# Values of the last 20 keys of every sequence, made once for six sequences at a time

## The chip, the cores and the metric

The kernel runs on one core of a Trainium2 chip. The metric is the device time of one execution in microseconds (us). Three runs of the kernel before took 3094.14, 3099.05 and 3100.45 us; the median is 3099.05 us.

## The reference

A decoder layer on 16 sequences of 56 tokens, width 512, in float32: a causal self-attention, then a cross-attention, then a routed mixture of 64 small experts, each on a layer norm of its input and with a residual. The change touches the cross-attention alone:

```python
hidden_states = jnp.concatenate([context, latents], axis=1)      # (16, 1500 + 56, 512)
q = (latents @ Wq).reshape(b, q_len, 4, 8, 128)
k = (hidden_states @ Wk).reshape(b, kv_len, 4, 128)
v = (hidden_states @ Wv).reshape(b, kv_len, 4, 128)
scores = jnp.einsum('bqhgd,bkhd->bhgqk', q, k) / math.sqrt(128)
attn = jax.nn.softmax(scores, axis=-1)
out = jnp.einsum('bhgqk,bkhd->bqhgd', attn, v) @ Wo
```

Each sequence has 1556 keys: 1500 of its context, then its own 56 tokens. The last 20 keys are its last 20 tokens.

## The kernel before, in words

Four stages follow each other with a barrier between them: self-attention, query projection, cross-attention, output projection with experts. Every float32 product is made of three matmuls in a rounded type (`mm3`, L84): each operand is split into a high part (rounded, by ScalarE) and a low part (the rest, by VectorE or GpSimd), and high by high, high by low and low by high are added up in PSUM on lines L86, L87 and L88.

**Query projection** (L517). TensorE goes through 16 pairs of heads; a head takes two column halves of 448 tokens with 12 matmuls each. ScalarE rounds the finished queries and the next weights, GpSimd makes the low weights, VectorE the low queries, and ScalarE's queue stores both. Beside the last pairs the engines prepare the next stage: ScalarE rounds the key and value weights (L611) and the first sequence's context (L605, 16 pieces), VectorE takes the low weights (L641) and eight low pieces of context (L647), GpSimd the other eight. VectorE's last two steps are the low queries of the last pair (L633). The stage ends when the last store has landed.

**Cross-attention** (L694). One loop over the sequences; each has four periods j = 0..3, one for each key/value head. Keys lie in 13 chunks: 12 of 128 and one of 20 (`CW`, L51). In what follows a period has two phases on TensorE:
- the *score phase*: for each chunk c, `weighted(j, c)` (three matmuls of 448 columns: values by softmax weights of the head before) and `scores(j, c-1)` (three matmuls of 448 columns). The last `weighted` has only the 20 keys on the contraction side.
- after it, in even periods the *value phase* (`values`, L1080): for each of the 13 chunks 12 matmuls of 256 columns make the values of two heads, two chunks to a PSUM bank n (7 banks' worth, the last with the 20 keys alone); in odd periods the *key phase* (`keys`, L1069). Four small groups of transposes for the softmax's maximum and sum stand between their pieces.

Every engine works through a list in a fixed order that the code writes out; the engines meet through semaphores that count steps (`need`, L91). PSUM banks are used in turn (`kv_bank`, L686): `scores(j, 0)` of an odd period needs the bank that value pair n = 5 was in, so ScalarE's high part (L852) and VectorE's low part (L951) of that pair must be done; `scores(j, 1)` waits in the same way for pair n = 6. In a value phase ScalarE also does the exponentials (L865) and the high weights (L873), and in period 2 the rounding of the next sequence's context (L842, 4 pieces after the first and 4 after the second exponential). High weights are made for pairs of chunks; pair 6 is the chunk of 20 keys.

Of the kernel before, what the change touches and what calls it, by code (L numbers as in the profile page):

```python
# [500 lines left out]

class Split:
# [14 lines left out]
def query_projection(nc, xn2T, w_q, q_dram, split, w_k, w_v, ctx_dram):  # L517
# [4 lines left out]
    with ExitStack() as ctx:  # L522
# [22 lines left out]

# [34 lines left out]
        def _(act):  # L580
# [35 lines left out]
            next_ctx((2, 3))  # L616
            two_heads(NP - 1, False)
            for k in range(2):
                act.wait_ge(stored[k], 32 * (NP + 1))

        @block.vector
        def _(dve):
# [21 lines left out]
            for n in range(2 * DC, 4 * DC):  # L644
# [3 lines left out]
                                        split.c_hi[:, c, group_cols(g)].bitcast(F32), ALU.subtract).then_inc(late_lo, 1)  # L648
            low_queries(NP - 1)

        @block.tensor
        def _(pe):
            pe.wait_ge(x_lo, DC)
            with pe.Fori(0, NP) as i:
# [9 lines left out]


NJ = KVH
NK, NV = 2 * NG, (NCH + 1) // 2
# [4 lines left out]
NPAIRS = (NCH + 1) // 2  # L672
PAIRS = [range(2 * p, min(2 * p + 2, NCH)) for p in range(NPAIRS)]
# [20 lines left out]
def cross_attention(nc, split, ident, ctx_dram, xn2T, q_dram, oT_dram):  # L694
# [6 lines left out]
    with ExitStack() as stack:  # L701
# [8 lines left out]
        vhi = m.sb("v_hi", [P, NCH, WC], F32R)  # L710
        vlo = m.sb("v_lo", [P, NCH, WC], F32R)
# [15 lines left out]
        raw_in = [m.sem(f"ctx_in{r}") for r in range(2)]  # L727
        c_hi, c_lo = m.sem("ctx_hi"), m.sem("ctx_lo")
# [16 lines left out]
        TAIL = (NB - 1, 1)  # L745

        def pair_slots(p):
            return slice(2 * (p % RING), 2 * (p % RING) + len(PAIRS[p]))

# [6 lines left out]
        def _(sp):  # L756
# [5 lines left out]
            def load(seq, g):  # L762
                w, r = min(GW[g], S_CTX - g * GROUP), g % 2
                sp.dma_start(craw[:, r, :, 0:w], ctx_dram[seq, :, :, g * GROUP:g * GROUP + w]).then_inc(raw_in[r], 16)
                if g == NG - 1:
                    sp.dma_start(craw[:, r, :, w:w + T], xn2T[:, :, bass.ds(seq * T, T)]).then_inc(raw_in[r], 16)

# [29 lines left out]
            queries(0, 0)  # L797
# [758 lines left out]
```

## Time and profile before

| | |
|---|---|
| median of three runs | 3099.05 us |
| profiled execution | 3099.89 us, of which the instructions span 3098.1 us |
| granted TensorE clock, mean | 0.983 of full speed |
| query projection on TensorE | 275.6 to 433.1 us |
| cross-attention on TensorE | 445.6 to 2798.6 us |

The profile is one execution. TensorE (PE) is busy 95% of the span; its weight loads (PEld) have a row of their own. Matmuls overlap, so the duration of one is longer than its share of the time: the time that a matmul takes in a stream is read from the distance between the starts of two neighbours. "idle before <-X" is the idle time of an engine before an instruction and what ended it.

### The profile page before, as it was taken

What the parts mean: (1) busy time and instruction counts of PE and PEld (TensorE: products, weight loads), DVE (VectorE), ACT (ScalarE), POOL (GpSimd) and SP (SyncE); (2) the same over time, 40 slices, a digit from 0 to 9 for tenths busy, and PEclk for the clock granted to TensorE, in tenths of its full rate; (3) what the DMA queues carried; (4) which work ended last, traced back from release to release, by engine and by line L of the source; (5) the groups of instructions that cost most, each with busy time, mean ns of one, the idle gap of its engine ahead of it and who ended that gap; (6) DMA issues with size and microseconds to landing.
All of it is one profiled execution on the core that took longest, in us unless ns stands there. A gap on an engine that the chain in (4) does not pass through costs nothing. (4 is left out here: it accounts for less than half of the span.)

```text
span 3098.1 us, 54346 instructions
## 1 busy us (share of the span) xinstructions
PE 2952.3 (95%) x17542; PEld 2673.0 (86%) x17542; DVE 2124.4 (69%) x2680; ACT 1710.4 (55%) x2672; POOL 1569.0 (51%) x1161
## 2 busy tenths in 40 slices
PE   7996989999999999999999999999999999988978
PEld 6775979998999999999999999999899999976866
DVE  4552237877877787778778777877787777882334
ACT  2332236656666666657666656666666666662321
POOL 0002224646575755647575746575656657552230
PEclk9997999999999999999999999999999999998989
DMA  1105650202021111111120202021211111004521
GB/s 59 36 24 203 242 183 16 60 19 61 20 69 31 49 40 40 40 40 40 49 60 19 61 19 61 19 62 30 57 40 40 40 40 40 19 16 144 195 72 42
DMA packets 277156, 185.14 MB, mean 60 GB/s; under 512 B 216944, under 2 KB 248160, under 8 KB 275760
## 3 DMA queue, kind: packets, MB, share of 16 engines
q1 hardware_dynamic: 262656, 147.46, 17.3%
q10 hardware_dynamic: 13440, 31.20, 2.7%
q8 instruction: 158, 2.59, 0.3%
q0 software_dynamic: 816, 3.19, 0.3%
q14 instruction: 86, 0.70, 0.1%
HBM read 128.60 MB, written 49.55 MB: 58 GB/s over the span
## 5 line engine op out<-in xcount | busy, mean ns | idle before, releaser
L821 POOL TENSOR_TENSOR ca_keysum<-ca_keysum,ca_weights 128x448 f32<-128x448 f32 (+1 forms) x704 | 1111.3, 1579 | 59.7
L986 DVE TENSOR_TENSOR ca_weights_lo<-ca_weights,ca_weights_hi 128x896 fp32r<-128x896 f32 (+1 forms) x448 | 611.8, 1372 | 59.6 <-ACT ca_weights_hi L873 59.4
L859 ACT ACTIVATE ca_weights<-ca_bank 128x448 f32<-128x448 f32 (+1 forms) x832 | 443.0, 542 | 303.3 <-PE ca_bank L88 276.8
L960 DVE TENSOR_TENSOR ca_keymax<-ca_bank,ca_keymax 128x448 f32<-128x448 f32 (+1 forms) x704 | 436.6, 620 | 154.9 <-ACT ca_weights L859 138.9
L86 PE MATMUL ca_bank<-split_w_hi,split_ctx_hi 128*128 128x256 f32 (+1 forms) x1664 | 475.3, 286 | 1.4 <-DVE ca_keymax L960 1.4
L971 DVE TENSOR_TENSOR ca_weights<-ca_weights,ca_max_wide 128x1792 f32<-128x1792 f32 (+1 forms) x256 | 419.2, 1659 | 77.8 <-PE ca_max_wide L1128 77.8
L88 PE MATMUL ca_bank<-split_w_hi,split_ctx_lo 128*128 128x256 f32 (+1 forms) x1664 | 466.5, 280 | 0.0
L87 PE MATMUL ca_bank<-split_w_lo,split_ctx_hi 128*128 128x256 f32 (+1 forms) x1664 | 465.5, 280 | 0.0
L873 ACT ACTIVATE ca_weights_hi<-ca_weights 128x896 fp32r<-128x896 f32 (+1 forms) x448 | 401.7, 897 | 115.2 <-PE ca_out L88 91.6
L818 POOL TENSOR_TENSOR ca_keysum<-ca_weights 128x448 f32<-128x448 f32 x64 | 74.3, 1161 | 675.7 <-ACT ca_weights L865 675.7
L86 PE MATMUL ca_bank<-split_ctx_hi,split_w_hi 128*128 128x384 f32 (+1 forms) x1024 | 355.8, 347 | 12.5 <-DMA ca_ident<-ident 12.5
L865 ACT ACTIVATE ca_weights<-ca_weights 128x1792 f32<-128x1792 f32 (+1 forms) x256 | 354.3, 1410 | 5.0 <-DVE ca_weights L971 4.9
L88 PE MATMUL ca_bank<-split_ctx_hi,split_w_lo 128*128 128x384 f32 (+1 forms) x1024 | 348.6, 340 | 0.0
L87 PE MATMUL ca_bank<-split_ctx_lo,split_w_hi 128*128 128x384 f32 (+1 forms) x1024 | 348.1, 340 | 0.0
L809 POOL TENSOR_TENSOR split_ctx_lo<-split_ctx_raw,split_ctx_hi 128x384 fp32r<-128x384 f32 (+1 forms) x240 | 239.9, 1031 | 200.8 <-ACT split_ctx_hi L842 200.8
L86 PE MATMUL ca_out<-ca_weights_hi,ca_v_hi 128*128 128x448 f32 (+1 forms) x832 | 312.6, 376 | 20.1 <-issue 10.7
L86 PE MATMUL ca_bank<-ca_q_hi,ca_k_hi 128*128 128x448 f32 (+1 forms) x832 | 311.6, 375 | 10.0 <-DVE ca_v_lo L951 8.6
L86 PEld LDWEIGHTS ca_bank<-split_w_hi,split_ctx_hi 128*128 128x128 f32 (+1 forms) x1664 | 301.6, 181 | 7.0 <-DVE ca_keymax L960 1.9
L88 PE MATMUL ca_bank<-ca_q_hi,ca_k_lo 128*128 128x448 f32 (+1 forms) x832 | 305.3, 367 | 0.0
L87 PEld LDWEIGHTS ca_bank<-split_w_lo,split_ctx_hi 128*128 128x128 f32 (+1 forms) x1664 | 302.6, 182 | 3.0
L87 PE MATMUL ca_out<-ca_weights_lo,ca_v_hi 128*128 128x448 f32 (+1 forms) x832 | 304.8, 366 | 0.0
L87 PE MATMUL ca_bank<-ca_q_lo,ca_k_hi 128*128 128x448 f32 (+1 forms) x832 | 304.6, 366 | 0.0
(167 smaller groups left out, 5461.5 us busy)
## 6 DMA issues: line engine op xcount, KB each, us to landing
split_ctx_raw<-ctx SPq DMA_DIRECT2D x45, 768.0 KB, 5.7
q<-qp_q_stage_hi ACTq DMA_DIRECT2D x32, 448.0 KB, 2.5
q<-qp_q_stage_lo ACTq DMA_DIRECT2D x32, 448.0 KB, 2.6
ca_q_hi<-q SPq DMA_DIRECT2D x64, 224.0 KB, 3.5
ca_q_lo<-q SPq DMA_DIRECT2D x64, 224.0 KB, 3.7
oT<-ca_out_stage SPq DMA_DIRECT2D x64, 224.0 KB, 2.8
oe_o_raw<-oT SPq DMA_DIRECT2D x32, 448.0 KB, 3.5
split_ctx_raw<-ctx SPq DMA_DIRECT2D x15, 696.0 KB, 4.6
```

Of the source, the lines that this page charges most:

```text
L86: nc.tensor.matmul(out, a[0], b[0], start=start, stop=False)
L87: nc.tensor.matmul(out, a[0], b[1], start=False, stop=False)
L88: return nc.tensor.matmul(out, a[1], b[0], start=False, stop=stop)
L809: nc.gpsimd.tensor_tensor(clo[:, c, s], craw[:, g % 2, c, 0:GW[g]], chi[:, c, s].bitcast(F32), ALU.subtract).then_inc(c_lo, 1)
L818: nc.gpsimd.tensor_tensor(su[:], pr[:, 0], pr[:, 1], ALU.add).then_inc(sum_ok, 1)
L821: nc.gpsimd.tensor_tensor(su[0:w], su[0:w], pr[0:w, c], ALU.add).then_inc(sum_ok, 1)
L859: nc.scalar.activation(pr[0:w, c], bank[0:w, c % NBANK, 0:NQ], ACT.Copy).then_inc(s_out, 1)
L865: nc.scalar.activation(pr[0:w, c0:c1], pr[0:w, c0:c1], ACT.Exp).then_inc(exp_ok, 1)
L873: nc.scalar.activation(pth[0:w, pair_slots(p)], pr[0:w, c:c + n], ACT.Copy).then_inc(hi_ok, 1)
L960: nc.vector.tensor_tensor(mx[0:w], bank[0:w, c % NBANK, 0:NQ], pr[0:w, 0] if c == 1 else mx[0:w], ALU.max).then_inc(max_ok, 1)
L971: nc.vector.tensor_tensor(pr[0:w, c0:c1], pr[0:w, c0:c1], wide[0:w, 0:NQ].unsqueeze(1).broadcast_to([w, c1 - c0, NQ]), ALU.subtract).then_ ...
L986: nc.vector.tensor_tensor(ptl[0:w, s], pr[0:w, c:c + n], pth[0:w, s].bitcast(F32), ALU.subtract).then_inc(lo_ok, 1)
```

## The change

The values of the last 20 keys leave the loop over the sequences. These keys are tokens, not context, so they are there in the query projection: ScalarE copies the last 20 tokens of all 16 sequences next to each other (`tails`), and before its last pair of heads TensorE makes the values of all four heads for 120 such tokens at a time (six sequences), three groups of 120, 120 and 80 rows with 12 matmuls of 512 columns each, in two PSUM banks of their own. ScalarE and VectorE split them into high and low part, and ScalarE's queue stores them in DRAM (`v_tail`). In the cross-attention SyncE loads a sequence's 20 rows three times, into partitions 0 to 19 (high), 32 to 51 (low) and 64 to 83 (high) of one tile; the partitions between are zero. The weights of the 20 keys are laid out to match (high, high, low), and one matmul over 84 partitions takes the place of the three of `weighted(j, 12)`. Value phases have 12 chunks and pairs n = 0 to 5.

```diff
+TAIL = KEYS - P * (NCH - 1)
+TAIL_ROWS = 32
+TAIL_M = 6 * TAIL
+TAIL_GROUPS = -(-NB * TAIL // TAIL_M)
+TAIL_STACK = 2 * TAIL_ROWS + TAIL
...
 # query projection, ScalarE
             with act.Fori(0, NP - 3) as i:
                 two_heads(i, True)
+            act.wait_ge(x_lo, DC)
+            for k, x in enumerate((xh, xl)):
+                nc.scalar.activation(tails[k].rearrange("p c (b t) -> p c b t", t=TAIL),
+                                     x[:].bitcast(F32).rearrange("p c (b t) -> p c b t", t=T)[:, :, :, T - TAIL:T],
+                                     ACT.Copy).then_inc(tails_ok, 1)
             act.wait_ge(next_w_in, 32)
...
             next_ctx((2, 3))
+            for g in range(TAIL_GROUPS):
+                k = g % 2
+                act.wait_ge(t_ps, g + 1)
+                if g >= 2:
+                    act.wait_ge(t_out[k], 32)
+                rows = tail_rows(g)
+                nc.scalar.activation(th[0:rows, k], tb[0:rows, k], ACT.Copy).then_inc(t_hi, 1)
+                for part, (staged, tile) in enumerate(((t_hi, th), (t_lo, tl))):
+                    act.wait_ge(staged, g + 1)
+                    act.dma_start(vt_dram[part, g * TAIL_M:g * TAIL_M + rows], tile[0:rows, k].bitcast(F32)).then_inc(t_out[k], 16)
             two_heads(NP - 1, False)
...
 # query projection, VectorE, after the low parts of the context
+            for g in range(TAIL_GROUPS):
+                dve.wait_ge(t_hi, g + 1)
+                if g >= 2:
+                    dve.wait_ge(t_out[g % 2], 32)
+                k, rows = g % 2, tail_rows(g)
+                nc.vector.tensor_tensor(tl[0:rows, k], tb[0:rows, k], th[0:rows, k].bitcast(F32), ALU.subtract).then_inc(t_lo, 1)
             low_queries(NP - 1)
...
 # query projection, TensorE
+            with pe.Fori(0, NP - 1) as i:
+                two_heads(i)
+            pe.wait_ge(tails_ok, 2)
+            pe.wait_ge(next_w_lo, 2)
+            for g in range(TAIL_GROUPS):
+                if g >= 2:
+                    pe.wait_ge(t_lo, g - 1)
+                a, rows = slice(g * TAIL_M, min((g + 1) * TAIL_M, NB * TAIL)), tail_rows(g)
+                for c in range(DC):
+                    last = mm3(nc, tb[0:rows, g % 2], (tails[0][:, c, a], tails[1][:, c, a]),
+                               (split.w_hi[:, 1, c], split.w_lo[:, 1, c]), start=(c == 0), stop=(c == DC - 1))
+                last.then_inc(t_ps, 1)
+            two_heads(NP - 1)
...
-NK, NV = 2 * NG, (NCH + 1) // 2
+NK, NV = 2 * NG, (NCH - 1) // 2
...
 # cross-attention, SyncE, in period 0 after the store
+                need(sp, pv_ok, unit, CHUNKS, 0)
+                sp.nop().then_inc(issue, 1)
+                for row, part in enumerate((0, 1, 0)):
+                    sp.dma_start(vtail[row * TAIL_ROWS:row * TAIL_ROWS + TAIL].bitcast(F32),
+                                 vt_dram[part, bass.ds(seq * TAIL, TAIL)]).then_inc(vt_in, 16)
...
 # cross-attention, ScalarE, high weights of pair 6
+                if p == NPAIRS - 1:
+                    need(act, pv_ok, unit, CHUNKS, j * NCH)
+                    for row in range(2):
+                        nc.scalar.activation(ptail[row * TAIL_ROWS:row * TAIL_ROWS + TAIL], pr[0:TAIL, c], ACT.Copy).then_inc(hi_ok, 1)
...
 # cross-attention, VectorE, low weights of pair 6
+                    row = 2 * TAIL_ROWS
+                    nc.vector.tensor_tensor(ptail[row:row + TAIL], pr[0:TAIL, c], ptail[0:TAIL].bitcast(F32),
+                                            ALU.subtract).then_inc(lo_ok, 1)
...
 # cross-attention, TensorE, weighted
+                if c == NCH - 1:
+                    if j == 1:
+                        need(pe, vt_in, unit, 48, 48)
+                    s = slice((j - 1) % NJ * HD2, ((j - 1) % NJ + 1) * HD2)
+                    nc.tensor.matmul(acc[:, h, 0:NQ], vtail[0:TAIL_STACK, s], ptail[0:TAIL_STACK],
+                                     start=False, stop=True).then_inc(pv_ok, 1)
...
-                for n in range(NK if j % 2 else NCH):
+                for n in range(NK if j % 2 else NCH - 1):
                     if j % 2 == 0:
                         values(unit, j, n)
```

GpSimd also sets the two tail tiles to zero once at the start of the cross-attention.

Three places show how the lists of instructions move. The first is TensorE at the end of a score phase, where `ca_out` is the sum of values by weights and `ca_bank` a chunk of scores; before:

```order
L88 MATMUL ca_bank<-ca_q_hi,ca_k_lo 128x448
L86 MATMUL ca_out<-ca_weights_hi,ca_v_hi 128x448
L87 MATMUL ca_out<-ca_weights_lo,ca_v_hi 128x448
L88 MATMUL ca_out<-ca_weights_hi,ca_v_lo 128x448
L86 MATMUL ca_bank<-ca_q_hi,ca_k_hi 128x448
```

and now:

```order
L86 MATMUL ca_bank<-ca_q_hi,ca_k_hi 128x448
L87 MATMUL ca_bank<-ca_q_lo,ca_k_hi 128x448
L88 MATMUL ca_bank<-ca_q_hi,ca_k_lo 128x448
L1198 MATMUL ca_out<-ca_weights_tail,ca_v_tail 128x448
L86 MATMUL ca_bank<-ca_q_hi,ca_k_hi 128x448
```

One matmul stands between scores of chunks 10 and 11 where three stood. The second place is TensorE at the end of a value phase (`ca_bank<-split_w` are values) and the start of the next score phase; before:

```order
L86 MATMUL ca_bank<-split_w_hi,split_ctx_hi 20x256
L87 MATMUL ca_bank<-split_w_lo,split_ctx_hi 20x256
L88 MATMUL ca_bank<-split_w_hi,split_ctx_lo 20x256
L86 MATMUL ca_out<-ca_weights_hi,ca_v_hi 128x448
L87 MATMUL ca_out<-ca_weights_lo,ca_v_hi 128x448
L88 MATMUL ca_out<-ca_weights_hi,ca_v_lo 128x448
L86 MATMUL ca_out<-ca_weights_hi,ca_v_hi 128x448
L87 MATMUL ca_out<-ca_weights_lo,ca_v_hi 128x448
L88 MATMUL ca_out<-ca_weights_hi,ca_v_lo 128x448
L86 MATMUL ca_bank<-ca_q_hi,ca_k_hi 128x448
```

and now:

```order
L86 MATMUL ca_bank<-split_w_hi,split_ctx_hi 128x256
L87 MATMUL ca_bank<-split_w_lo,split_ctx_hi 128x256
L88 MATMUL ca_bank<-split_w_hi,split_ctx_lo 128x256
L86 MATMUL ca_out<-ca_weights_hi,ca_v_hi 128x448
L87 MATMUL ca_out<-ca_weights_lo,ca_v_hi 128x448
L88 MATMUL ca_out<-ca_weights_hi,ca_v_lo 128x448
L86 MATMUL ca_out<-ca_weights_hi,ca_v_hi 128x448
L87 MATMUL ca_out<-ca_weights_lo,ca_v_hi 128x448
L88 MATMUL ca_out<-ca_weights_hi,ca_v_lo 128x448
L86 MATMUL ca_bank<-ca_q_hi,ca_k_hi 128x448
```

The 12 matmuls of the 20 keys, of which the first fence shows the last three, are gone: two `weighted` of three matmuls now follow the last full chunk directly, and then comes the first score, which needs value pair 5. The third place is VectorE at the end of the query projection; before:

```order
L641 TENSOR_TENSOR split_w_lo<-qp_wkv_raw,split_w_hi 128x2048 x2
L633 SCALAR_TENSOR_TENSOR qp_q_stage_lo<-qp_q,qp_q_stage_hi 128x896 x2
L647 TENSOR_TENSOR split_ctx_lo<-qp_ctx_late,split_ctx_hi 128x384 x4
L647 TENSOR_TENSOR split_ctx_lo<-qp_ctx_late,split_ctx_hi 128x404 x4
L633 SCALAR_TENSOR_TENSOR qp_q_stage_lo<-qp_q,qp_q_stage_hi 128x896 x2
```

and now:

```order
L675 TENSOR_TENSOR split_w_lo<-qp_wkv_raw,split_w_hi 128x2048 x2
L667 SCALAR_TENSOR_TENSOR qp_q_stage_lo<-qp_q,qp_q_stage_hi 128x896 x2
L681 TENSOR_TENSOR split_ctx_lo<-qp_ctx_late,split_ctx_hi 128x384 x4
L681 TENSOR_TENSOR split_ctx_lo<-qp_ctx_late,split_ctx_hi 128x404 x4
L688 TENSOR_TENSOR qp_v_tail_lo<-qp_v_tail,qp_v_tail_hi 120x512 x2
L688 TENSOR_TENSOR qp_v_tail_lo<-qp_v_tail,qp_v_tail_hi 80x512
L667 SCALAR_TENSOR_TENSOR qp_q_stage_lo<-qp_q,qp_q_stage_hi 128x896 x2
```

The three low parts of the tail values stand behind all eight low pieces of the context, and ahead of the last pair's low queries. TensorE's third group waits for the first of them.

## Rows read from the trace of the kernel before

**Rows 1.** From the page: busy time of the engines, share of the span, instructions
```profile
PE 2952.3 (95%) x17542; PEld 2673.0 (86%) x17542; DVE 2124.4 (69%) x2680; ACT 1710.4 (55%) x2672; POOL 1569.0 (51%) x1161
```

**Rows 2.** Waits of PE: on whom, us in total, times, longest us
```profile
PE ca_bank L86 <- DVE ca_v_lo L951: 8.6, 14, 0.6
```

**Rows 3.** Timeline of PE: start us, us; 20-key values, then the next score phase
```profile
1001.28 0.28 PE L86 MATMUL ca_bank<-split_w_hi,split_ctx_hi 128*20 128x256 f32 x1
...
1002.67 0.36 PE L86 MATMUL ca_out<-ca_weights_hi,ca_v_hi 128*128 128x448 f32 x1
...
1004.67 0.47 PE L86 MATMUL ca_bank<-ca_q_hi,ca_k_hi 128*128 128x448 f32 x1 [0.62 <-DVE ca_v_lo L951]
1004.98 0.36 PE L87 MATMUL ca_bank<-ca_q_lo,ca_k_hi 128*128 128x448 f32 x1
```

**Rows 4.** Window in that value phase (period 2): us, busy PE, PEld, DVE, ACT, POOL, clock
```profile
989.80:1003.40 13.60, 13.60 (x116) 13.33 (x114) 10.08 (x11) 13.57 (x21) 12.41 (x12) 1.00 0.28 76
```

**Rows 5.** Timeline of DVE before that score: value pairs 5 and 6
```profile
1003.94 1.00 DVE L951 TENSOR_TENSOR ca_v_lo<-ca_bank,ca_v_hi 128x512 fp32r<-128x512 f32 x2
```

**Rows 6.** The same in period 0: pair 5 on DVE, then PE
```profile
1076.17 0.69 DVE L951 TENSOR_TENSOR ca_v_lo<-ca_bank,ca_v_hi 128x512 fp32r<-128x512 f32 x1 [0.64 <-ACT ca_v_hi L852]
...
1076.73 0.36 PE L86 MATMUL ca_out<-ca_weights_hi,ca_v_hi 128*128 128x448 f32 x1
...
1077.96 0.36 PE L86 MATMUL ca_bank<-ca_q_hi,ca_k_hi 128*128 128x448 f32 x1
```

**Rows 7.** Timeline of PE and PEld: weighted values of the 20 keys, between two scores
```profile
1017.38 0.37 PE L88 MATMUL ca_bank<-ca_q_hi,ca_k_lo 128*128 128x448 f32 x1
...
1017.67 0.18 PEld L86 LDWEIGHTS ca_out<-ca_weights_hi,ca_v_hi 20*128 20x128 f32 x1 [0.31 <-issue]
1017.68 0.46 PE L86 MATMUL ca_out<-ca_weights_hi,ca_v_hi 20*128 20x448 f32 x1
...
1018.79 0.37 PE L87 MATMUL ca_bank<-ca_q_lo,ca_k_hi 128*128 128x448 f32 x1
```

**Rows 8.** Timeline: transposes over 112 partitions behind a matmul over 128
```profile
1024.28 0.34 PE L88 MATMUL ca_bank<-split_ctx_hi,split_w_lo 128*128 128x384 f32 x1
1024.28 0.50 PEld L1128 LDWEIGHTS ca_max_wide<-ca_ident,ca_rowmax 112*128 112x128 f32 x4
1024.45 0.55 PE L1128 MATMUL ca_max_wide<-ca_ident,ca_rowmax 112*128 112x112 f32 x4
```

**Rows 9.** Timeline: the end of the query projection
```profile
411.82 1.29 POOL L572 TENSOR_TENSOR qp_w_lo<-qp_w_raw,qp_w_hi 128x512 fp32r<-128x512 f32 x1 [5.03 <-ACT qp_w_hi L596]
...
413.51 0.36 PE L86 MATMUL qp_q<-qp_xn_hi,qp_w_hi 128*128 128x448 f32 x1
...
423.23 0.37 PE L86 MATMUL qp_q<-qp_xn_hi,qp_w_hi 128*128 128x448 f32 x1
...
436.67 1.08 DVE L633 SCALAR_TENSOR_TENSOR qp_q_stage_lo<-qp_q,qp_q_stage_hi 128x896 fp32r<-128x896 f32 x1
...
438.22 0.92 ACT L592 ACTIVATE qp_q_stage_hi<-qp_q 128x896 fp32r<-128x896 f32 x1 [8.03 <-DVE qp_q_stage_lo L633]
```

**Rows 10.** Groups by form on ACT: busy us, mean ns of one | idle before
```profile
L611 ACT ACTIVATE split_w_hi<-qp_wkv_raw 128x2048 fp32r<-128x2048 f32 x2 | 3.7, 1906 | 1.3 <-DVE qp_q_stage_lo L633 1.3
...
L873 ACT ACTIVATE ca_weights_hi<-ca_weights 20x448 fp32r<-20x448 f32 x64 | 36.8, 575 | 3.0 <-PE ca_out L88 0.3
```

**Rows 11.** Windows, columns as in rows 4: three at the lower clock, one of 512-column matmuls
```profile
445.60:449.60 4.00, 4.00 (x13) 4.00 (x14) 0.00 (x0) 0.00 (x0) 0.00 (x0) 0.50 1.10 227
...
26.30:29.80 3.50, 3.07 (x10) 1.53 (x8) 2.47 (x5) 1.31 (x3) 0.00 (x0) 0.51 0.00 0
...
2770.70:2784.30 13.60, 6.56 (x22) 5.43 (x23) 11.29 (x11) 9.03 (x8) 8.22 (x5) 0.50 0.08 17
...
2830.00:2930.00 100.00, 100.00 (x443) 82.81 (x442) 30.42 (x21) 30.98 (x42) 27.30 (x21) 1.00 0.58 194
```

**Rows 12.** Timeline of PE in the self-attention: a pause ahead of the second of these windows
```profile
24.95 1.01 PE L439 MATMUL sa_scores<-sa_k_blockdiag,sa_qT 128*112 128x448 f32 x2 [1.89 <-DVE sa_qT L315]
```

More of the change, by code:

```diff
@@ L540, in query_projection @@
         stored = [m.sem(f"stored{k}") for k in range(2)]
+        tails = [raw[:, :, k * NB * TAIL:(k + 1) * NB * TAIL].bitcast(F32R) for k in range(2)]
+        tails_ok = m.sem("tail_tokens")
+        t_ps, t_hi, t_lo = (m.sem(n) for n in ("v_tail_ps", "v_tail_hi", "v_tail_lo"))
+        t_out = [m.sem(f"v_tail_stored{k}") for k in range(2)]
         next_w_in, next_c_in = m.sem("next_w_in"), m.sem("next_ctx_in")
@@ L619, in _ @@
                 act.wait_ge(stored[k], 32 * (NP + 1))
+                act.wait_ge(t_out[k], 32 * len(range(k, TAIL_GROUPS, 2)))
         @block.vector
@@ L652, in _, with two_heads @@
         def _(pe):
-            pe.wait_ge(x_lo, DC)
-            with pe.Fori(0, NP) as i:
+            def two_heads(i):
                 for k in range(2):
@@ L709, in cross_attention @@
         klo = m.sb("k_lo", [P, 2, KEYS], F32R)
-        vhi = m.sb("v_hi", [P, NCH, WC], F32R)
-        vlo = m.sb("v_lo", [P, NCH, WC], F32R)
+        vhi = m.sb("v_hi", [P, NCH - 1, WC], F32R)
+        vlo = m.sb("v_lo", [P, NCH - 1, WC], F32R)
+        vtail = m.sb("v_tail", [P, D], F32R)
+        ptail = m.sb("weights_tail", [P, NQ], F32R)
         pr = m.sb("weights", [P, NCH, NQ])
@@ L789, in run @@
                         store(unit, j)
+                    if j == 0:
+                        tail_values(unit)
                     if j == 2 and not last:
@@ L839, in high_ctx @@
                 need(act, raw_in[g % 2], unit, per, per if g >= 2 else 16)
-                need(act, kv_ps, unit, KV_BATCH, KV_FROM[3] + group_chunks(g)[-1] // 2 + 1)
+                need(act, kv_ps, unit, KV_BATCH, KV_FROM[3] + min(group_chunks(g)[-1] // 2 + 1, NV))
                 for c in range(DC):
@@ L982, in low_weights @@
             def low_weights(unit, j, p):
-                c, n = PAIRS[p][0], len(PAIRS[p])
-                w, s = CW[c], pair_slots(p)
-                need(dve, hi_ok, unit, NJ * NPAIRS, j * NPAIRS + p + 1)
-                nc.vector.tensor_tensor(ptl[0:w, s], pr[0:w, c:c + n], pth[0:w, s].bitcast(F32), ALU.subtract).then_inc(lo_ok, 1)
+                c = 2 * p
+                if p == NPAIRS - 1:
+                    need(dve, hi_ok, unit, NJ * NHI, (j + 1) * NHI)
+                    row = 2 * TAIL_ROWS
+                    nc.vector.tensor_tensor(ptail[row:row + TAIL], pr[0:TAIL, c], ptail[0:TAIL].bitcast(F32),
+                                            ALU.subtract).then_inc(lo_ok, 1)
+                else:
+                    s = pair_slots(p)
+                    need(dve, hi_ok, unit, NJ * NHI, j * NHI + p + 1)
+                    nc.vector.tensor_tensor(ptl[:, s], pr[:, c:c + 2], pth[:, s].bitcast(F32), ALU.subtract).then_inc(lo_ok, 1)
             def divide(unit, j):
@@ L1054, in _ @@
             for p in range(RING, NPAIRS):
-                low_weights(TAIL, -1, p)
-            row_sum(TAIL, 0)
-            divide(TAIL, 0)
+                low_weights(LAST, -1, p)
+            row_sum(LAST, 0)
+            divide(LAST, 0)
         @block.tensor
@@ L1179, in _ @@
             for c in range(NCH):
-                weighted(TAIL, 0, c)
-            turn_sum(TAIL, 0)
-            wide_sum(TAIL, 0)
+                weighted(LAST, 0, c)
+            turn_sum(LAST, 0)
+            wide_sum(LAST, 0)
 def output_and_experts(nc, ident, x1, oT_dram, w_o, w_er, w_eb, out):
@@ L1549 @@
     mats = {k: nc.dram_tensor(k, v.shape, mybir.dt.float32, kind="ExternalInput").ap() for k, v in lay.items()}
-    for name, shape in (("x1", (NTOK, D)), ("xn2T", (P, DC, NTOK)), ("q", (2, P, H2, NTOK)), ("oT", (P, H2, NTOK))):
+    for name, shape in (("x1", (NTOK, D)), ("xn2T", (P, DC, NTOK)), ("q", (2, P, H2, NTOK)),
+                        ("v_tail", (2, NB * TAIL, D)), ("oT", (P, H2, NTOK))):
         mats[name] = nc.dram_tensor(name, shape, mybir.dt.float32, kind="Internal").ap()
```

77 lines of the change are left out of this document (45 added, 32 removed).

## Prediction

> **What bounds the kernel.** I read the page first: TensorE is busy 95% of the span, the next engine 69% [rows 1]. So time is TensorE's, and an instruction taken from it is worth its share of the stream, except where TensorE then arrives early at a wait. The list of its waits came next, because it says where that happens. The one that matters here is the first score of an odd period waiting for VectorE's low part of a value pair: 14 times, at most 0.6 us [rows 2]. Then I read the timeline around the three places that the change touches, start by start: the end of the value phases [rows 3 to 6], the 20-key chunk in the score phases [rows 7], and the end of the query projection [rows 9]. The reader is to see that the same cut is worth different amounts in periods 0 and 2, and that the new work in the query projection lands behind an engine that is late already.
>
> **Value phases.** The 12 matmuls of the 20 keys start at 1001.28 and the next instruction at 1002.67 [rows 3]: 1.39 us, twice per sequence, 32 times in all. In which of them is it gained?
>
> Period 2. After the value phase two `weighted` of three matmuls run, 1.23 us at the distance of rows 6 (1076.73 to 1077.96). So TensorE could have started the score at 1002.67 + 1.23 = 1003.90; it started at 1004.67 [rows 3], because VectorE's pair 5 began only at 1003.94 [rows 5]. Start to start that is 0.73 us. What made VectorE late is ScalarE, which is busy 13.57 of the 13.60 us before [rows 4] with exponentials, high parts and the next context; none of this gets shorter ahead of pair 5. TensorE will come 1.39 us earlier and wait 1.39 us longer, with an idle time of 0.62 + 1.39 = 2.0 us. Gain 0, in the 15 sequences that round a next context. The other bound is the full 1.39, 21 us in all, if ScalarE's chain moved with TensorE; with ScalarE full I take 0.
>
> Period 0. ScalarE has no context to round, and VectorE idled 0.64 us before pair 5, which began at 1076.17 [rows 6]. By the 0.73 us above the score may start at 1076.90. TensorE would arrive at 1077.96 - 1.39 = 1076.57. It waits 0.33 us, and a matmul whose weights could not be loaded ahead has 0.31 us to the next start instead of 0.20 (1004.67 to 1004.98) [rows 3], so 0.1 more. Gain 1.39 - 0.43 = 0.96 us, in 16 sequences and in period 2 of the last one (no next context): 17 x 0.96 = **16.3 us**. What is late next is the pair-5 chain TensorE, ScalarE, VectorE, TensorE.
>
> ScalarE's and VectorE's steps on pair 6 go as well; they stood behind pair 5, beside TensorE's stream, and are worth nothing. `scores(j, 1)` no longer waits for pair 6, but for pair 1, long done.
>
> **Score phases.** From the last matmul of one score (1017.38) to the second of the next (1018.79) it is 1.41 us [rows 7]. Five steps of 1.23 / 6 = 0.205 us [rows 6] would be 1.02; so 0.39 us are pauses at the 20-row matmuls. The row shows why: their weight load does not run beside the matmul before, it starts at 1017.67, with the matmul itself, after 0.31 us of idle loader. What does one matmul over 84 partitions cost? No row has one. The nearest below is this one of 20 partitions: with all four pauses kept, two matmuls are saved, 0.41 us. The nearest above has 112: its loads start at 1024.28, beside the matmul over 128, and the first follows after 0.17 us, the usual distance of that 384-column stream [rows 8]; no pause. 84 is nearer to 112 (28 rows) than to 20 (64), so I take no pause: 1.41 less three steps of 0.205 is 0.80 us saved. The phases run without another wait of TensorE up to this place, so it counts in full 63 times; the 64th, at the end of the stage, lies in a tail that waits for GpSimd's sum. 63 x 0.80 = **50.4 us**; with the pauses kept 63 x 0.41 = 25.8.
>
> The Trainium skill, TensorEngine Tiling (Array Packing), section Key Properties, has a rule for this: a change of the tiling mode empties TensorE, while a change of the tile within a mode does not, and its modes have 128, 64 or 32 rows. By it 20 rows are in another mode than their neighbours and 84 are in the same, and the saving is the 50.4 above; a reading in which any smaller row count counts as a change gives 25.8. Rows 7 and 8 agree with it at 20 and at 112 rows.
>
> ScalarE copies the high weights of the 20 keys twice: one more of 0.575 us per head [rows 10]. It stands in the middle of the score phase, and ScalarE is busy 55% overall [rows 1], waiting for each score; five banks lie between. I cost it at 0; if nothing hid it, 64 x 0.575 = 37 us. The wait for the 20 rows from DRAM comes in period 1, a whole value phase after their load was issued: 0. On SyncE that load stands ahead of period 2's queries only. GpSimd's zeroing falls before its first work of the stage: 0.
>
> **The query projection.** Step by step, from rows 9.
> - ScalarE's two copies of the tokens are 128 x 1280 each; at 1906 ns for 2048 [rows 10] an estimate of 1.2 us each, 2.4 together. They stand ahead of the work that leads to the low weights ending at 411.82 + 1.29 = 413.11, of which TensorE has need at 413.51. Slack 0.4, so TensorE is late by 2.0, say 2.1 with the signal.
> - TensorE reaches the tails at 423.23 + 2.1 = 425.3. Groups 1 and 2 are 24 matmuls of 512 columns at 100/443 = 0.226 us [rows 11]: 5.4, to 430.7. Group 3 waits for VectorE's first low part.
> - That stands behind the eight low pieces of context, which ended at 436.67 and now, as ScalarE starts their high parts 2.1 later, at 438.8; with 0.69 for a 512-wide low part [rows 6], 439.5.
> - TensorE has then been idle almost 9 us. In this trace such a pause ends at the lower level, 1.2 GHz, and 4.0 us of work pass before 2.4 is back; there 13 matmuls of 384 columns take 4.00 us, so one of 512 takes 0.41 [rows 11]. Group 3: 4.0 us for nearly 10, 0.5 for the rest, to 444.0.
> - The last pair of heads takes 9.72 (413.51 to 423.23): 453.8. ScalarE takes the last queries 0.2 later, at 454.0, where it was 438.22. Everything behind is as before.
>
> Cost 454.0 - 438.2 = **15.8 us**. From below: if group 3 did not wait, TensorE would be at the end 2.1 + 36 x 0.226 = 10.2 later than before, and of that 4.9 lay in the wait that VectorE causes now (from its end at 433.1 to 438.0): 5.3. From above, all of group 3 and four more microseconds at the lower clock: 19.
>
> **Sum.** 16.3 + 50.4 - 15.8 = 50.9 us. The profiled execution took 3099.89 us, 1.8 around a span of 3098.1; it becomes 3049.0. The median of the runs is 0.84 below the profiled one: 3048.1.
>
> **Rivals.**
> 1. *The 84-row matmul pauses like the 20-row one.* For it: the same pattern of a smaller contraction between full ones [rows 7]. Against: rows 8. Gain 16.3 + 25.8 - 15.8 = 26.3: 3072.8. Chance 0.13.
> 2. *The longer pause in period 2 lowers the clock.* 2.0 us of idle time in each of 15 sequences, where 0.62 stood. For it: in the self-attention a pause of 1.89 us stood shortly before a stretch at 0.51 [rows 12, 11]. Against: that engine's work around it was thin, here it is dense on both sides. Half of each slow stretch is lost. At the shortest stretch, 3.5 us, 15 x 1.75 = 26 us go, and it is 3074: chance 0.07. It turns the sign from 50.9 / 15 = 3.4 us lost per sequence, a stretch of 6.8 us; at the 13.6 us of rows 11 it is 15 x 6.8 = 102 lost: 3150, **slower**. Chance 0.05. The Trainium skill, TensorE: Matmul & The Clock Gate, section Loop structure matters more than you think, names long waits between matmuls as what takes the clock down; rows 11 agree for pauses of several microseconds, and no row here has 2 us amid dense work.
> 3. *ScalarE's second copy is not hidden*, and scores wait for it: 37 lost, 3085. Against: ScalarE waits for TensorE in that phase, not the other way. Chance 0.04.
> 4. *More is gained*: group 3 does not wait (10.5 less cost, 3038), or period 2 moves with TensorE (up to 21 more, 3027). Chance 0.07, almost all of it for the first.
>
> **Numbers.** My forecast has 0.64: 3048.1, on its own within 3041 to 3055. The range, 3036 to 3080, takes in rivals 1, the mild form of 2 and the first of 4. About 6 us, 0.2%, is what a measurement here tells from no change. Slower: the hard form of 2 and a little for what I do not see, 0.06; within 0.2%: 0.03, a middle form of 2; faster 0.91.
>
> **What would show it.** Score phases 0.80 us shorter say that 84 rows do not pause; 0.41 says rival 1. First scores of period 3 that wait 2.0 us for VectorE's low values, and of period 1 that wait 0.3, show the two halves of the value cut. A wait of TensorE of nearly 9 us ahead of the third group, and the cross-attention's first matmul near 461 instead of 445.6, show the query projection. A granted clock below 1 inside the cross-attention's loop would make the prediction wrong, and so would a wait of the 84-row matmul for its weights or its 20 rows.

## The result, and the profile after

The changed kernel took 3062.97 us (median of 4 runs, 3060.94 to 3066.52) against 3099.29 before: a ratio of 0.9887, interval 0.987 to 0.9904. It is 36 us faster, where 51 were forecast. The profiled execution took 3066.52 us, 33.4 less than the profiled one of before, and is the slowest of its four runs. All rows below are of single profiled executions.

The page, engine by engine as in [rows 1]:

```profile
PE 2892.5 (94%) x17066; PEld 2640.4 (86%) x17066; DVE 2160.0 (70%) x2651; ACT 1735.7 (57%) x2709; POOL 1579.0 (52%) x1163
```

TensorE has 476 matmuls less, but its busy time fell by 60 us and the span by only 33.

The waits of TensorE (on whom, us in total, times, longest us) answer to [rows 2]:

```profile
PE ca_bank L86 <- DVE ca_v_lo L1029: 31.9, 28, 2.0
...
PE qp_v_tail L86 <- DVE qp_v_tail_lo L688: 8.4, 1, 8.4
...
PE ca_bank L86 <- DVE ca_keymax L1038: 3.8, 11, 1.2
```

The timeline of TensorE at the head of period 3, then of period 1 (start us, us; idle time and who ended it in brackets), answers to [rows 3, 6]:

```profile
1009.74 0.37 PE L88 MATMUL ca_out<-ca_weights_hi,ca_v_lo 128*128 128x448 f32 x1
1012.11 0.48 PE L86 MATMUL ca_bank<-ca_q_hi,ca_k_hi 128*128 128x448 f32 x1 [2.00 <-DVE ca_v_lo L1029]
...
1083.28 0.37 PE L88 MATMUL ca_out<-ca_weights_hi,ca_v_lo 128*128 128x448 f32 x1
1083.92 0.47 PE L86 MATMUL ca_bank<-ca_q_hi,ca_k_hi 128*128 128x448 f32 x1 [0.27 <-DVE ca_v_lo L1029]
```

The two pauses have the forecast lengths, 2.0 and 0.3 us. What follows the long one was forecast as unlikely. Windows of 4 us behind it, one for each of the 15 sequences, five of them shown (us, busy PE, granted clock, DMA share, GB/s):

```profile
585.79:589.79 4.00, 3.67 (x11) 0.62 1.01 266
727.59:731.59 4.00, 3.82 (x19) 1.00 1.02 263
868.97:872.97 4.00, 3.82 (x12) 0.64 1.04 268
1011.93:1015.93 4.00, 3.83 (x13) 0.69 1.01 265
1154.65:1158.65 4.00, 3.82 (x19) 1.00 1.00 264
```

In ten of the fifteen the granted clock is below 1: 3.4 us at the lower level, 1.2 GHz, and 11 to 13 matmuls where 19 pass otherwise. Such a stretch is called a fall below. A phase so hit lasts 19.3 us from its first weighted matmul to the first key matmul, the others 17.7. Ten times 1.6 us are 16 us.

The 84-row matmul, which answers to [rows 7]:

```profile
1026.38 0.37 PE L88 MATMUL ca_bank<-ca_q_hi,ca_k_lo 128*128 128x448 f32 x1
1026.58 0.37 PE L1198 MATMUL ca_out<-ca_weights_tail,ca_v_tail 84*128 84x448 f32 x1
1026.79 0.36 PE L86 MATMUL ca_bank<-ca_q_hi,ca_k_hi 128*128 128x448 f32 x1
1026.99 0.36 PE L87 MATMUL ca_bank<-ca_q_lo,ca_k_hi 128*128 128x448 f32 x1
```

Every step is 0.20 or 0.21 us: no pause. From the L88 to the second matmul of the next score it is 0.61 us, 0.80 less than the 1.41 of before.

The end of the query projection, on TensorE and VectorE, answers to [rows 9]:

```profile
415.83 0.53 PE L86 MATMUL qp_q<-qp_xn_hi,qp_w_hi 128*128 128x448 f32 x1 [1.79 <-POOL qp_w_lo L590]
...
427.23 0.40 PE L86 MATMUL qp_v_tail<-split_w_hi,qp_xn_raw 128*120 128x512 f32 x1
...
430.45 10.19 DVE L681 TENSOR_TENSOR split_ctx_lo<-qp_ctx_late,split_ctx_hi 128x384 fp32r<-128x384 f32 x8 [0.98 <-ACT split_ctx_hi L623]
440.57 0.68 DVE L688 TENSOR_TENSOR qp_v_tail_lo<-qp_v_tail,qp_v_tail_hi 120x512 fp32r<-120x512 f32 x1
...
441.30 0.71 PE L86 MATMUL qp_v_tail<-split_w_hi,qp_xn_raw 128*80 128x512 f32 x1 [8.36 <-DVE qp_v_tail_lo L688]
...
466.03 0.69 PE L86 MATMUL ca_bank<-split_ctx_hi,split_w_hi 128*128 128x384 f32 x1 [9.30 <-DMA ca_ident<-ident]
```

And windows behind its two waits (busy PE, PEld, DVE, ACT, POOL, then granted clock, DMA share, GB/s):

```profile
416.20:419.50 3.30, 3.30 (x10) 2.97 (x9) 3.02 (x2) 2.28 (x6) 1.28 (x1) 0.50 1.01 339
441.30:446.75 5.45, 5.45 (x13) 3.41 (x14) 0.69 (x1) 0.60 (x2) 0.00 (x0) 0.50 0.47 135
```

The cross-attention starts at 466.03, where it was 445.58: 20.45 us later, not 15.8. This distance differs from execution to execution: seven profiles, of the changed kernel and of six runs below, have the same query projection, and count 15.8 to 20.6 us. From the first matmul of the stage to the first of the cross-attention, which leaves out what happened before the stage, it is 186.5 to 190.1 us (190.1 here), where it was 169.9: 16.6 to 20.2 us more.

### The profile page after: what moved, and what is told of

Same layout as the page of the kernel before. It is cut to its first block and busy times, and to the rows that moved or that the text cites. A ratio compares the mean times of both kernels' runs of the same rounds, so it can differ in the third digit from the quotient of the medians.

```text
span 3064.7 us, 53262 instructions
## 1 busy us (share of the span) xinstructions
PE 2892.5 (94%) x17066; PEld 2640.4 (86%) x17066; DVE 2160.0 (70%) x2651; ACT 1735.7 (57%) x2709; POOL 1579.0 (52%) x1163
## 3 DMA queue, kind: packets, MB, share of 16 engines
q1 hardware_dynamic: 264096, 149.43, 17.6%
## 5 line engine op out<-in xcount | busy, mean ns | idle before, releaser
L1070 DVE TENSOR_TENSOR ca_weights_lo<-ca_weights,ca_weights_hi 128x896 fp32r<-128x896 f32 x384 | 581.8, 1525 | 56.5 <-ACT ca_weights_hi L950 56.0
L86 PE MATMUL ca_bank<-split_w_hi,split_ctx_hi 128*128 128x256 f32 x1536 | 443.0, 288 | 5.2 <-DVE ca_keymax L1038 3.8
L88 PE MATMUL ca_bank<-split_w_hi,split_ctx_lo 128*128 128x256 f32 x1536 | 431.1, 281 | 0.0
L87 PE MATMUL ca_bank<-split_w_lo,split_ctx_hi 128*128 128x256 f32 x1536 | 430.1, 280 | 0.0
L950 ACT ACTIVATE ca_weights_hi<-ca_weights 128x896 fp32r<-128x896 f32 x384 | 364.5, 949 | 104.5 <-PE ca_out L88 88.7
L88 PE MATMUL ca_bank<-split_ctx_hi,split_w_lo 128*128 128x384 f32 (+1 forms) x1024 | 348.7, 341 | 0.0
L87 PE MATMUL ca_bank<-split_ctx_lo,split_w_hi 128*128 128x384 f32 (+1 forms) x1024 | 347.9, 340 | 0.0
L88 PE MATMUL ca_bank<-ca_q_hi,ca_k_lo 128*128 128x448 f32 (+1 forms) x832 | 308.4, 371 | 0.0
L87 PE MATMUL ca_bank<-ca_q_lo,ca_k_hi 128*128 128x448 f32 (+1 forms) x832 | 308.0, 370 | 0.0
L86 PEld LDWEIGHTS ca_bank<-split_w_hi,split_ctx_hi 128*128 128x128 f32 x1536 | 288.9, 188 | 20.0 <-DVE ca_keymax L1038 20.0
L86 PE MATMUL ca_out<-ca_weights_hi,ca_v_hi 128*128 128x448 f32 x768 | 286.4, 373 | 17.1 <-issue 9.9
L87 PEld LDWEIGHTS ca_bank<-split_w_lo,split_ctx_hi 128*128 128x128 f32 x1536 | 290.0, 189 | 0.0
L88 PEld LDWEIGHTS ca_bank<-split_w_hi,split_ctx_lo 128*128 128x128 f32 x1536 | 288.9, 188 | 0.0
```

Of the source, the lines that this page charges most:

```text
L86: nc.tensor.matmul(out, a[0], b[0], start=start, stop=False)
L87: nc.tensor.matmul(out, a[0], b[1], start=False, stop=False)
L88: return nc.tensor.matmul(out, a[1], b[0], start=False, stop=stop)
L950: nc.scalar.activation(pth[:, pair_slots(p)], pr[:, c:c + 2], ACT.Copy).then_inc(hi_ok, 1)
L1070: nc.vector.tensor_tensor(ptl[:, s], pr[:, c:c + 2], pth[:, s].bitcast(F32), ALU.subtract).then_inc(lo_ok, 1)
```

## The experiments

All are edits of the changed kernel, timed in the same way against the kernel before; times are medians of 4 or 5 runs, to be compared with 3063.

**The pause of period 2.** First the work that was taken out is put back where it was worth nothing, in period 2 alone:

```diff
                     if n == 3 and before:
                         wide_sum(unit, j)
+                if j == 2:
+                    kv_free(unit, j, NV)
+                    c = NCH - 1
+                    w, a, s = CW[c], slice(c * P, c * P + CW[c]), slice(j * HD2, (j + 2) * HD2)
+                    for d in range(DC):
+                        mm3(nc, bank[0:w, kv_bank(j, NV), 0:WC], (chi[:, d, a], clo[:, d, a]),
+                            (w_hi[:, 1, d, s], w_lo[:, 1, d, s]), d == 0, d == DC - 1)
```

> The changed kernel, with the 12 matmuls of the last 20 keys put back at the end of the value phase of period 2 only (their output is read by nobody). TensorE gets 16 x 1.39 = 22 us more to do. Theory (TensorE waits 2.0 us there anyway, and this idle time in dense work takes the clock down in about ten of the fifteen sequences, 1.6 us each): the idle time falls back to about 0.6 us, the clock stays at 1 in the loop, and the kernel is faster by some 16 us: 3047. Rival 1 (the clock falls for a reason other than this pause): the falls stay, no change, 3063. Rival 2 (the added work is paid in full): 3083.

3049.28 us (ratio 0.9844, 0.9826 to 0.9863). More work on the bounding engine made the kernel 14 us faster. Its first score of period 3, and the loop's granted clock:

```profile
1008.63 0.47 PE L86 MATMUL ca_bank<-ca_q_hi,ca_k_hi 128*128 128x448 f32 x1 [0.62 <-DVE ca_v_lo L1029]
```

```profile
605.00:2710.00 2105.00, 2076.18 (x12819) 1954.32 (x12818) 1745.58 (x2028) 1417.20 (x2191) 1338.98 (x945) 1.00 0.17 43
```

The pause is 0.62 us again and none of the fifteen windows shows a clock below 1. The value phase of period 2 is 1.38 us longer, the score phase behind it 1.36 shorter than an undisturbed one: the cut itself is worth 0 there, as forecast.

With half of those matmuls (`range(DC // 2)`):

> The changed kernel, with 6 of the 12 matmuls of the last 20 keys put back at the end of the value phase of period 2 only (read by nobody), so that TensorE's pause ahead of the first score of period 3 is about 1.3 us, between the 2.0 us of the changed kernel and the 0.6 us with all 12. Theory (it is the length of this pause that takes the clock down): fewer falls in the loop than the nine to twelve seen with 2.0 us, perhaps none, 3047 to 3057. Rival (any pause above that of the kernel before does it): some ten falls as with 2.0 us, 3063.

3048.44 us (ratio 0.9836, 0.9819 to 0.9852).

```profile
1005.06 0.48 PE L86 MATMUL ca_bank<-ca_q_hi,ca_k_hi 128*128 128x448 f32 x1 [1.30 <-DVE ca_v_lo L1029]
```

At 1.30 us no sequence of fifteen shows a fall; at 2.0 us it is ten in the changed kernel and 7 to 12 in the other profiles with that pause.

Then the pause itself is taken away: ScalarE rounds the second group of the next context at the end of the value phase, and GpSimd takes its low part later to match.

```diff
                             high_weights(unit, j, 1)
-                            if j == 2 and ctx_next:
-                                high_ctx(unit, 1)
...
                         if n == 4:
                             high_weights(unit, j, 2)
+                        if n == 5 and j == 2 and ctx_next:
+                            high_ctx(unit, 1)
...
-                        if j == 2 and not last and part < 2:
-                            low_ctx(unit, part)
+                        if j == 2 and not last and part in (0, 2):
+                            low_ctx(unit, part // 2)
```

> The changed kernel, with ScalarE's rounding of the second group of the next context moved from the middle of the value phase of period 2 to its end, and GpSimd's low part of it behind the sums of eight key chunks. Theory (the 2.0 us pause of TensorE ahead of the first score of period 3 is ScalarE's chain, in which this rounding takes 1.75 us): the pause shrinks to 0.3 to 0.6 us, 1.4 to 1.7 us in each of 15 sequences, 21 to 25 us, and the clock no longer falls, 16 us more: 3022 to 3026. Rival (the rounding then delays the scores' copies or the low parts that the key phase waits for, and the wait only moves there): 3045 to 3063, or slower.

3028.34 us (ratio 0.9773, 0.9757 to 0.9789), 35 us less. Its waits and clock, to be read beside those of the changed kernel:

```profile
PE ca_bank L86 <- DVE ca_v_lo L1029: 12.0, 28, 0.6
```

```profile
605.00:2690.00 2085.00, 2057.11 (x12641) 1936.08 (x12640) 1745.28 (x2026) 1416.44 (x2193) 1342.95 (x945) 1.00 0.17 43
```

20 us of waiting go and so do the falls. The place bound by ScalarE's chain was bound only by the order of that chain.

**The value cut in period 0.** The same 12 matmuls put back in period 0 (`if j == 0`):

> The changed kernel, with the 12 matmuls of the last 20 keys put back at the end of the value phase of period 0 only (their output is read by nobody). Theory (as predicted, TensorE gained 0.96 of their 1.39 us there, 0.43 us went into the wait for VectorE's low part of pair 5): 0.96 x 16 = 15 us lost, 3078, and the clock falls of period 2 stay. Rival 1 (nothing waits, the full 1.39): 22 us, 3085. Rival 2 (period 0 is bound by ScalarE and VectorE as period 2 is): no loss, 3063.

3076.29 us (ratio 0.993, 0.9913 to 0.9947), 13.3 lost, 0.83 per sequence.

```profile
PE ca_bank L86 <- DVE ca_v_lo L1029: 28.0, 14, 2.0
```

The 14 waits of period 1 are gone, those of period 3 stay.

**The stack.** Three matmuls of 20 rows instead of one of 84:

```diff
-                    nc.tensor.matmul(acc[:, h, 0:NQ], vtail[0:TAIL_STACK, s], ptail[0:TAIL_STACK],
-                                     start=False, stop=True).then_inc(pv_ok, 1)
+                    for k in range(3):
+                        last = nc.tensor.matmul(acc[:, h, 0:NQ], vtail[0:TAIL, s], ptail[0:TAIL], start=False, stop=(k == 2))
+                    last.then_inc(pv_ok, 1)
```

> The changed kernel, but the stacked matmul of the last 20 keys is replaced by three matmuls over 20 partitions, in the shape of the kernel before (all three take the high parts, so the low parts are left out of the output). Everything else of the change stays. Theory (two matmuls of 0.205 us and 0.39 us of pauses come back, 0.80 us at 63 places, less what the new wait for the key maximum at the head of the even value phases takes up, 0.2 to 0.45 us at 31 of them): 40 to 50 us lost, 3103 to 3113, and score phases of period 2 near 16.3 us again instead of 15.7. Rival (most of the gain came with the values, the stacking is worth the two matmuls only): 26 us, 3089.

3111.51 us (ratio 1.0043, 1.0029 to 1.0057): 48.5 lost, slower than the kernel before. And three of 84 rows (`TAIL_STACK` for `TAIL`):

> The changed kernel, with the stacked matmul over 84 partitions issued three times in place of once (the output then counts the last 20 keys three times). Theory (84 partitions run without a pause, and a matmul more costs its 0.205 us): 0.41 us at 63 places, 26 us, less the part that the wait for the key maximum takes up: 3080 to 3089, about half of what three matmuls over 20 partitions lose. Rival (any matmul over fewer rows pauses, or the gain lay in the number of matmuls alone): the same loss as with three over 20.

3080.6 us (ratio 0.9941, 0.9925 to 0.9958): 17.6 lost. TensorE in the first and in the second:

```profile
1034.09 0.37 PE L88 MATMUL ca_bank<-ca_q_hi,ca_k_lo 128*128 128x448 f32 x1
1034.39 0.88 PE L1199 MATMUL ca_out<-ca_weights_tail,ca_v_tail 20*128 20x448 f32 x3
...
1035.50 0.37 PE L87 MATMUL ca_bank<-ca_q_lo,ca_k_hi 128*128 128x448 f32 x1
```

```profile
1026.06 0.37 PE L88 MATMUL ca_bank<-ca_q_hi,ca_k_lo 128*128 128x448 f32 x1
1026.26 0.78 PE L1199 MATMUL ca_out<-ca_weights_tail,ca_v_tail 84*128 84x448 f32 x3
...
1027.09 0.36 PE L87 MATMUL ca_bank<-ca_q_lo,ca_k_hi 128*128 128x448 f32 x1
```

From L88 to L87 it is 1.41 us with three of 20 and 1.03, five steps of 0.205, with three of 84. So the row count alone, with the same number of matmuls, costs 0.38 us of pauses; at which count between 20 and 84 they end, no run shows. Both profiles showed 7 falls of the clock where the changed kernel's showed ten, 3 x 1.6 = 5 us that the losses hide: an estimate of 53 and 22 in all, since the falls of the other timed runs are not known. In the profiles, from the first matmul of the cross-attention to its last score phase, the two take 47.6 and 20.8 us longer than the changed kernel, with the 5 us some 52 and 25; the second kernel's query projection was 5 us shorter in its profile.

**The query projection.** Three PSUM banks for the tails, so that group 3 waits for nobody:

```diff
-        tb = m.ps("v_tail", [P, 2, BANK])
+        tb = m.ps("v_tail", [P, 3, BANK])
...
-                if g >= 2:
-                    pe.wait_ge(t_lo, g - 1)
...
-                    last = mm3(nc, tb[0:rows, g % 2], (tails[0][:, c, a], tails[1][:, c, a]),
+                    last = mm3(nc, tb[0:rows, g], (tails[0][:, c, a], tails[1][:, c, a]),
```

> The changed kernel, with three PSUM banks instead of two for the stacked tail values, so that the third group's matmuls need not wait for VectorE's first low part. Theory (the query projection costs 20.5 us, most of it TensorE's 8.4 us pause ahead of group 3 and the half clock after it): the pause goes, the 12 matmuls of group 3 take 0.23 us each instead of 0.43, so about 8.4 + 2.5 = 11 us are gained and the cross-attention's first matmul stands near 455 instead of 466: 3052 against the changed kernel's 3063. Rival (VectorE is late anyway, and the pause only moves behind the last pair of heads): the first matmul stays near 466, 3063.

3058.88 us (ratio 0.987, 0.9853 to 0.9886): 4 us less, not 11. The pause in the stage went, as the theory said:

```profile
413.81 0.48 PE L86 MATMUL qp_q<-qp_xn_hi,qp_w_hi 128*128 128x448 f32 x1 [1.78 <-POOL qp_w_lo L590]
...
430.61 0.40 PE L86 MATMUL qp_v_tail<-split_w_hi,qp_xn_raw 128*80 128x512 f32 x1
...
454.15 0.69 PE L86 MATMUL ca_bank<-split_ctx_hi,split_w_hi 128*128 128x384 f32 x1 [12.26 <-DMA ca_ident<-ident]
```

The pause is gone, and the cross-attention starts 11.9 us earlier. Not all of that is the bank's. The stage itself starts 2.0 us earlier in this execution (its first matmul at 273.93, against 275.93), and its wait of 1.78 us near 414 brings no fall, where the changed kernel's of 1.79 us brought one. From the first matmul of the stage to the first of the cross-attention it is 180.2 us, against 186.5 and 187.2 in the two profiles without the bank that show no such fall either and take the same 9.73 us for a pair of heads (those with three matmuls of 84 rows and with half of the matmuls put back in period 2): by these single profiles the bank is worth 6 to 7 us, not 11. And this profile has 12 falls of the clock in the loop, two more than the changed kernel's: 3.2 us given back. What is left is near the 4 us of the medians; the falls of the other timed runs are not known.

With the token copies moved ahead of ScalarE's loop as well:

```diff
+            act.wait_ge(x_lo, DC)
+            for k, x in enumerate((xh, xl)):
...
             with act.Fori(0, NP - 3) as i:
                 two_heads(i, True)
-            act.wait_ge(x_lo, DC)
-            for k, x in enumerate((xh, xl)):
...
```

> The third PSUM bank again, and ScalarE's two copies of the tail tokens moved ahead of its loop over the heads, where it waits for TensorE. Theory (the copies make TensorE 1.8 us late at 413.7 and so cause the 3.4 us at half clock that follow): besides the 11 us of the third bank 1.8 + 1.7 = 3.5 us are gained, first matmul of the cross-attention near 451.5, 3048. Rival (the clock falls at 416 for another reason, or the copies now delay the first heads by their 2.5 us): no more than the third bank alone gains, 3052 to 3055.

3051.98 us (ratio 0.9851, 0.9834 to 0.9867). The wait near 414 is gone:

```profile
451.99 0.69 PE L86 MATMUL ca_bank<-split_ctx_hi,split_w_hi 128*128 128x384 f32 x1 [12.63 <-DMA ca_ident<-ident]
```

14.0 of the 20.45 us are back, 14.5 were expected. From the stage's first matmul it is 178.5 us, 1.8 less than with the bank alone. That is the wait; the profile with the bank alone had no fall there to lose.

**A better version.** Third bank, early copies and late rounding together:

> The changed kernel with the third PSUM bank, the early token copies and the late rounding of the next context together. Theory (the gains of 11 and 35 us have different places, TensorE's wait in the query projection and its pause in period 2): they add, 3063 - 46 = 3017. Rival (the clock falls, which took back part of the third bank's gain, come back or move): 3028 or more.

3022.37 us (ratio 0.9749, 0.9728 to 0.9771), its runs spread from 3016.1 to 3028.4. Its loop has no falls; the profiled one starts the stacked tails at 429.3, 8 us later than the kernel with the bank and the copies alone, though the two have the same instructions up to there. By the traces 5.4 us of it lie before the query projection (first matmul at 278.92 against 273.54), and most of the rest in its pace: a pair of heads takes 9.92 us in this execution and 9.73 in the other. Three of the seven profiles named above have the 9.92 too; what sets it stays open. Then a third weighted chunk ahead of the first score of odd periods:

```diff
-                    if c >= 1:
-                        scores(unit, j, c - 1)
-                scores(unit, j, NCH - 1)
+                    lead = 1 + j % 2
+                    if c >= lead:
+                        scores(unit, j, c - lead)
+                for c in range(NCH - lead, NCH):
+                    scores(unit, j, c)
```

> The version with the third bank, the early token copies and the late rounding of the next context, and in odd periods TensorE takes three weighted chunks instead of two ahead of the first score. Theory (the pauses left there, 0.4 us in period 1 and 0.6 us in period 3, are the chain through ScalarE and VectorE for pair 5, which three more matmuls of 0.2 us cover): 0.4 to 0.6 us in each of 31 odd periods, 12 to 18 us, 3005 to 3010 against that version's 3022. Rival (the scores, now one chunk later, end with two in a row, and the key maximum is late at the head of the key phase): no gain, 3022 or slower.

3009.01 us (ratio 0.9712, 0.9696 to 0.9728), the fastest measured, 90 us below the kernel before. The wait for the low values is gone from its list; part of it stands at the key maximum instead, as the rival had it (4.4 us, 13 times, without the third chunk):

```profile
PE ca_bank L86 <- DVE ca_keymax L1036: 8.8, 29, 1.1
```

Last, the zeroing:

```diff
+            pool.wait_ge(idn_in, 16)
             nc.gpsimd.memset(vtail[:].bitcast(F32), 0.0).then_inc(zero_ok, 1)
```

> The version with the third bank, the early token copies, the late rounding and three weighted chunks ahead of the first score, with GpSimd's two zeroing steps held back until the identity has landed. Theory (in the kernel before, the identity's load took 1.8 us from issue to landing; with the zeroing beside it it took 3.1 to 4.0 in six kernels, and the cross-attention's first matmul waits for it): the load takes about 1.8 us again, the first matmul stands near 3.6 + 1.8 + 0.2 us behind the last store of the queries instead of 7.2 to 7.4, a gain of 1.7 us, too little for the times: 3007 against 3009. Rival (the load is slow for another reason, such as the stores before it): 3 us or more as before.

3011.08 us (ratio 0.9716, 0.97 to 0.9733), no difference in the times, as was expected of 1.7 us. The load of the identity, for which the cross-attention's first matmul waits (KB, us from issue to landing), before, changed, and here, from three traces:

```profile
ca_ident<-ident SPq DMA_DIRECT2D x1, 64.0 KB, 1.8
```

```profile
ca_ident<-ident SPq DMA_DIRECT2D x1, 64.0 KB, 3.5
```

```profile
ca_ident<-ident SPq DMA_DIRECT2D x1, 64.0 KB, 1.7
```

## Why the prediction was right in sign, and its gain 15 us too high

**Value phases.** Right. Period 0: 0.96 us forecast, 0.83 measured by putting the work back; the wait is 0.44 us from start to start (1083.28 to 1083.92, less a step of 0.20), not 0.33. Period 2: 0 forecast, 0.02 measured, and 0.9 in the last sequence. What the cut did to the clock in period 2 stands below.

**Score phases.** Right. 0.80 us forecast; 0.80 between the rows, about 53 us in all with the correction for the clock, against 50.4. Rival 1 is false: 84 rows do not pause, and the three of 84 show that it is the row count that matters. The rule of the Trainium skill that was weighed there, TensorEngine Tiling (Array Packing), section Key Properties, gave the same 50.4; the pauses at 20 rows and none at 84 agree with it. Part of the difference is a wait that the prediction did not list, for the key maximum: at the transposes behind the first value chunk in the kernel before, at the first value matmul in the changed one. Waits of TensorE from 500 to 2680 us, first before, then after:

```profile
PE ca_max_wide L1123 <- DVE ca_keymax L960: 8.7, 28, 0.5
```

```profile
PE ca_bank L86 <- DVE ca_keymax L1038: 2.4, 9, 0.3
```

6 us of it went.

**ScalarE's second copy.** Right: no engine waited for line 946. Rival 3 is false.

**The query projection.** The cost was put too low: 15.8 us forecast, 20.45 in this profile. The order of events was as written, group 3 behind the eight low pieces of context. One term was wrong in every profile. "GpSimd's zeroing falls before its first work of the stage: 0" leaves out the load of the identity, for which TensorE waits: beside the zeroing it took 3.5 us instead of 1.8 (2.6 to 3.5 in the seven profiles), and with the zeroing held back until it has landed, 1.7.

The rest was longer in this execution, and part of that is chance. Behind the first wait, 1.79 us, the clock falls, 3.4 us at the lower level, some 1.7 lost; the prediction gave a fall only to the long pause. All 12 matmuls of group 3 ran at the lower level at 0.43 us, to 446.5, instead of ten, to 444.0. But of the eight profiles with that first wait (1.6 to 1.8 us) only this one and the one with the late rounding show a fall behind it. The same wait, and the window behind it (columns as in the result), where half of the matmuls were put back in period 2, and the first matmul of the cross-attention with three matmuls of 84 rows:

```profile
415.62 0.47 PE L86 MATMUL qp_q<-qp_xn_hi,qp_w_hi 128*128 128x448 f32 x1 [1.78 <-POOL qp_w_lo L590]
```

```profile
416.00:419.30 3.30, 3.30 (x18) 3.07 (x17) 3.04 (x2) 2.28 (x6) 1.30 (x1) 1.00 1.02 350
```

```profile
461.35 0.69 PE L86 MATMUL ca_bank<-split_ctx_hi,split_w_hi 128*128 128x384 f32 x1 [8.40 <-DMA ca_ident<-ident]
```

In these two profiles group 3 took 4.1 and 4.4 us, where 4.5 were forecast, and ScalarE took the last queries 15.6 and 15.5 us later than before, counted from the stage's first matmul: the forecast 15.8. In the other five it was 18.1 to 18.4, two of them with the fall and three with pairs of heads at 9.92 us.

**The clock inside the loop.** This is the main error: the prediction put the longer pause of period 2 at 0, and it cost 16 us. The mild form of rival 2 had 26 us and a chance of 0.07; it happened in ten of fifteen sequences. By the prediction's own words, a granted clock below 1 inside the loop would make it wrong, and in this step it was. The time, 3063, lies outside the 3041 to 3055 of the forecast on its own, and inside the stated 3036 to 3080, which took this rival in. The argument against it, that the work around the pause is dense, did not hold: with the pause cut short, by more work or by another order on ScalarE, the granted clock is 1.00 throughout the loop. The Trainium skill, TensorE: Matmul & The Clock Gate, section Loop structure matters more than you think, calls VectorE's copies out of PSUM harmless to the clock, with the next matmuls following at once, and gives a DMA wait of 8 us as the bad case. In this trace the next matmuls do not follow at once, and a wait of 2.0 us for VectorE to read a bank of PSUM is enough, in ten of fifteen sequences.

**The sum.** 13.3 (period 0) + 0.9 (period 2 of the last sequence) + 53 - 20.5 - 16 = 31, where the profiled executions differ by 33.4; the 2.7 us between are not placed. The 36 of the medians is 3 us more; profiles of the same pause have 7 to 12 falls, and those of the same query projection differ by 3.6 us in it, so single executions differ by as much.

## What to carry to other kernels

Work removed ahead of a wait lengthens the wait; ask not only whether the time comes back but what the longer pause does to the clock behind it. A term "gain 0" can be a loss, and the test is cheap: put idle work back and see whether the kernel gets faster. When a pause is one engine's full queue, look at the order in that queue before calling it bound: one rounding step moved by a few microseconds was worth as much here as the whole change.

## What was not expected of the hardware

- The same 2.0 us pause brings a fall in some sequences and not in others (7 to 12 of 15); 1.3 us brought none. In the query projection 1.6 to 1.8 us brought one in two profiles of eight.
- Three matmuls over 20 partitions between full ones take 0.38 us more than three over 84.
- Two GpSimd zeroing steps of 0.5 us beside a 64 KB load issued by SyncE go with 0.9 to 2.2 us more until it lands (2.6 to 4.0 in eleven profiles, 1.8 in the kernel before). The steps themselves take the same 0.5 us each with the load beside them and without; why the load is late, no run here shows.
